# A two-layer GRU with a mixture behind it: r transposed alone, tanh of z as a factor of the state scan, GpSimd on the states

### Which function is being tuned?

```
hg = h @ Whh.T + bhh                  # for each of 1024 steps, 2 layers
r = sigmoid(xr + hr); z = sigmoid(xz + hz)
n = tanh(xn + r * hn)
h = (1 - z) * n + z * h
...
gated = gate * h2 + h2                # gate per batch and feature, from the context
x = x + gated @ W_out.T + b_out
x = x + mixture(x)                    # a shared MLP and 8 experts, top 2, by token
```

### What does the change do?

r is transposed alone (64 columns, PSUM), then n, then z (64 columns, into SBUF); ScalarE takes tanh of r and of z in two activations, the second straight into the scan's factors. The state scan has four elements per unit and not three: n, then h - n, then tanh (h - n) + n, then half of that plus h/2. GpSimd writes the h/2 of each step and layer, copies layer 1's states to the history, and gates four chunks at a time in place.

```
-ELT = 3
+ELT = 4
+ROW = 2 + UB * ELT            # a row has 10 elements, before 7
...
 def dve_turn(v, l, t):
-    v.transpose(turned[l].rearrange("p g i b -> p g b i"),
-                gates[l][p][:, U:3 * U].rearrange("p (g b i) -> p g b i", g=2, i=32)).then_inc(s["turn"], 1)
+    v.transpose(r_pre[l].rearrange("p i b -> p b i"), blocks(gates[l][p][:, 2 * U:3 * U])).then_inc(s["turn"], 1)
     v.transpose(n_first[l][:, :, :, 2].rearrange("p i b -> p b i"), blocks(gates[l][p][:, 0:U])).then_inc(s["for_n"], 1)
+    v.transpose(z_pre[l][:].rearrange("p i b -> p b i"), blocks(gates[l][p][:, U:2 * U])).then_inc(s["turn"], 1)
...
-def dve_keep(v, l, t):
-    v.tensor_scalar(cell_part(factors[l][:], 2), z_th[l][:, own_rows(j)], 0.5, 0.5, ALU.mult, ALU.add).then_inc(s["for_h"], 1)
...
 def dve_h(v, l, t):
     v.wait_ge(s["for_h"], 2 * (j + 1))
-    v.tensor_tensor_scan(step_cells(l, (j + 1) % CH, 0), factors[l][:, 1:OWN], step_cells(l, j), 0.0, ALU.mult, ALU.add)
+    v.tensor_tensor_scan(step_cells(l, (j + 1) % CH, 0), factors[l][:, 2:], step_cells(l, j), 0.0, ALU.mult, ALU.add)
...
-def dve_history(v, at, done):
-    v.tensor_tensor(rows(hist[:, :, at:at + ROWS - B]), rows(held(1)[:, :, B:]), gate.to_broadcast([P, KT, CH - 1, B]), ALU.mult)
-    v.tensor_tensor(rows(hist[:, :, at + ROWS - B:at + ROWS]), rows(held(1)[:, :, 0:B]), gate.to_broadcast([P, KT, 1, B]), ALU.mult)
...
 def act_step(act, l, t):
-    act.wait_ge(s["turn"], j + 1)
-    act.activation(th_cells[l][:, 0:p + 2:p + 1, own, :, 0], turned[l][:, :, own], ACT.Tanh, scale=0.5).then_inc(s["for_n"], 1)
+    act.wait_ge(s["turn"], 2 * j + 1)
+    act.activation(n_second[l][p][:, own, :, 0], r_pre[l][:, own], ACT.Tanh, scale=0.5).then_inc(s["for_n"], 1)
+    act.wait_ge(s["turn"], 2 * j + 2)
+    act.activation(cell_part(factors[l][:], 2), z_pre[l][:, own], ACT.Tanh, scale=0.5)
     act.wait_ge(s["n"], j + 1)
     (tanh of n into the cells as before)
...
+def pool_half(pool, l, t):
+    (waits for the state scan of the step before)
+    pool.tensor_scalar(cell_part(step_rows(l, j), 3), cell_part(step_rows(l, j), 1), 0.5, None, ALU.mult)\
+        .then_inc(sets[l][p]["for_h"], 1)
+def copy_states(pool, to, l, done):
+    pool.tensor_copy(to[:, :, 0:ROWS - B], held(l)[:, :, B:])
+    pool.tensor_copy(to[:, :, ROWS - B:], held(l)[:, :, 0:B]).then_inc(done, 1)
+def gate_history(pool, at, done):
+    for kt in range(KT):
+        for b in range(B):
+            rows = hist[:, kt, at + b:at + TG:B]
+            last = pool.tensor_scalar(rows, rows, gate1[:, kt, b:b + 1], None, ALU.mult)
+    last.then_inc(done, 1)
```

More of the change, by code:

```diff
@@ L21 @@
 LAG = CH + 3
-ELT = 3
-HELD = 1
-ROW = 1 + UB * ELT
-OWN = B * ROW
+ELT = 4
+ROW = 2 + UB * ELT
+STEP = B * ROW
 HS, E, HE = 512, 8, 256
@@ L78, in busy @@
             return at in ((1, 0), ((1 + LAG) % CH, 1))
-        return at in ((12, 0), (2, 0), (LAG % CH, 1))
+        return at in ((12, 0), (2, 0))
     def half(self, name):
@@ L143, in gru_moe_kernel @@
         stage = [sb(f"stage{l}", P, KT, ROWS) for l in range(2)]
-        cells = [sb(f"cells{l}", P, CH * OWN) for l in range(2)]
-        factors = [sb(f"factors{l}", P, OWN) for l in range(2)]
+        cells = [sb(f"cells{l}", P, CH * STEP) for l in range(2)]
+        factors = [sb(f"factors{l}", P, STEP) for l in range(2)]
         n_first = [sb(f"n_first{l}", P, ROWS, UB, 3) for l in range(2)]
-        th_cells = [sb(f"th_cells{l}", P, 3, ROWS, UB, 3) for l in range(2)]
-        z_th = [th_cells[l][:, 0, :, :, 0] for l in range(2)]
-        n_second = [[th_cells[l][:, 1 + p] for p in range(2)] for l in range(2)]
+        z_pre = [sb(f"z_pre{l}", P, ROWS, UB) for l in range(2)]
+        n_second = [[sb(f"n_second{l}_{p}", P, ROWS, UB, 3) for p in range(2)] for l in range(2)]
         x2 = sb("x2", P, KT, TG)
@@ L180, in gru_moe_kernel @@
         ups = [banks[5 + i][:, :].rearrange("p (m n) -> p m n", n=TG) for i in range(2)]
-        turned = [banks[7][:, 2 * ROWS * UB * l:2 * ROWS * UB * (l + 1)].rearrange("p (g i b) -> p g i b", g=2, b=UB) for l in range(2)]
-        n_scan = [banks[7][:, 4 * ROWS * UB + 3 * B * UB * l:4 * ROWS * UB + 3 * B * UB * (l + 1)] for l in range(2)]
+        r_pre = [banks[7][:, ROWS * UB * l:ROWS * UB * (l + 1)].rearrange("p (i b) -> p i b", b=UB) for l in range(2)]
+        n_scan = [banks[7][:, 2 * ROWS * UB + 3 * B * UB * l:2 * ROWS * UB + 3 * B * UB * (l + 1)] for l in range(2)]
         s_ld = sem("s_ld")
@@ L222, in own_rows, with step_rows, step_cells @@
             return slice(B * j, B * j + B)
-        def by_row(ap):
-            return ap.rearrange("p (r x) -> p r x", x=ROW)
         def cell_part(ap, e):
-            return by_row(ap)[:, :, 1 + e:ROW:ELT]
-        def step_cells(l, j, first=1):
-            return cells[l][:, j * OWN + first:(j + 1) * OWN - 1 + first]
+            return ap.rearrange("p (r x) -> p r x", x=ROW)[:, :, 2 + e::ELT]
+        def step_rows(l, j):
+            return cells[l][:, j * STEP:(j + 1) * STEP]
+        def step_cells(l, j, first=2):
+            return cells[l][:, j * STEP + first:(j + 1) * STEP - 2 + first]
         def held(l):
-            return cell_part(cells[l][:], HELD).rearrange("p r k -> p k r")
+            return cell_part(cells[l][:], 1).rearrange("p r k -> p k r")
         def state_tile(l, j, kt):
@@ L375, in dve_n @@
                 .then_inc(s["n"], 1)
-        def dve_keep(v, l, t):
-            p, j = t // CH % 2, t % CH
-            s = sets[l][p]
-            v.tensor_scalar(cell_part(factors[l][:], 2), z_th[l][:, own_rows(j)], 0.5, 0.5, ALU.mult, ALU.add).then_inc(s["for_h"], 1)
         def dve_h(v, l, t):
@@ L389, in dve_h @@
             v.wait_ge(s["for_h"], 2 * (j + 1))
-            v.tensor_tensor_scan(step_cells(l, (j + 1) % CH, 0), factors[l][:, 1:OWN], step_cells(l, j), 0.0, ALU.mult, ALU.add)\
+            v.tensor_tensor_scan(step_cells(l, (j + 1) % CH, 0), factors[l][:, 2:], step_cells(l, j), 0.0, ALU.mult, ALU.add)\
                 .then_inc(s["h"], 1)
-        def dve_history(v, at, done):
-            gate = gate1[:].unsqueeze(2)
-            rows = lambda ap: ap.rearrange("p k (j b) -> p k j b", b=B)
-            v.tensor_tensor(rows(hist[:, :, at:at + ROWS - B]), rows(held(1)[:, :, B:]), gate.to_broadcast([P, KT, CH - 1, B]), ALU.mult)
-            v.tensor_tensor(rows(hist[:, :, at + ROWS - B:at + ROWS]), rows(held(1)[:, :, 0:B]), gate.to_broadcast([P, KT, 1, B]), ALU.mult)\
-                .then_inc(done, 1)
         def dve_slots(v, s0, n, base):
@@ L412, in dve_slots @@
                         turn_xn(v, 0, 1 - p)
-                    dve_keep(v, 0, t0)
                 mixture_at(v, "dve", s, 0, base)
@@ L422, in dve_slots @@
                     dve_n(v, 1, t1)
[L423 to L430, removed]
                 mixture_at(v, "dve", s, 1, base)
@@ L437, in act_step @@
             own = own_rows(j)
-            act.wait_ge(s["turn"], j + 1)
+            act.wait_ge(s["turn"], 2 * j + 1)
             if j == CH - 1 and t < T - 1:
                 act.wait_ge(s["go"], 1)
-            act.activation(th_cells[l][:, 0:p + 2:p + 1, own, :, 0], turned[l][:, :, own], ACT.Tanh, scale=0.5).then_inc(s["for_n"], 1)
+            act.activation(n_second[l][p][:, own, :, 0], r_pre[l][:, own], ACT.Tanh, scale=0.5).then_inc(s["for_n"], 1)
+            act.wait_ge(s["turn"], 2 * j + 2)
+            act.activation(cell_part(factors[l][:], 2), z_pre[l][:, own], ACT.Tanh, scale=0.5)
             act.wait_ge(s["n"], j + 1)
-            n = n_scan[l].rearrange("p (i b e) -> p i b e", i=B, e=3)[:, :, :, 2]
-            act.activation(by_row(cells[l][:, j * OWN:(j + 1) * OWN])[:, :, 1:ROW].rearrange("p i (b e) -> p i b e", e=ELT)[:, :, :, 0::2],
-                           n.unsqueeze(3).to_broadcast([P, B, UB, 2]), ACT.Tanh).then_inc(s["for_h"], 1)
+            n = n_scan[l].rearrange("p (i b e) -> p i b e", i=B, e=3)[:, :, :, 2:]
+            to = step_rows(l, j).rearrange("p (i x) -> p i x", x=ROW)[:, :, 2:].rearrange("p i (b e) -> p i b e", e=ELT)[:, :, :, 0::2]
+            act.activation(to, n.to_broadcast([P, B, UB, 2]), ACT.Tanh).then_inc(s["for_h"], 1)
             if j == 1 and places_biases(t):
@@ L466, in act_slots @@
                 mixture_at(act, "act", s, 1, base)
+        def pool_half(pool, l, t):
+            p, j = t // CH % 2, t % CH
+            if j:
+                pool.wait_ge(sets[l][p]["h"], j)
+            elif t:
+                pool.wait_ge(sets[l][1 - p]["go"], 1)
+                pool.wait_ge(sets[l][1 - p]["h"], CH)
+            pool.tensor_scalar(cell_part(step_rows(l, j), 3), cell_part(step_rows(l, j), 1), 0.5, None, ALU.mult)\
[9 more added lines that the diff above has]
+            last.then_inc(done, 1)
         def pool_slots(pool, s0, n, base):
@@ L474, in pool_slots @@
                     pool.wait_ge(s_mix, B * NTB * KT)
+                if t0 is not None:
+                    pool_half(pool, 0, t0)
                 if j == 0 and s <= T:
```

(26 more changed lines are left out.)

### What does the profiler show before the change?

How to read it: one execution, slowest core, us unless ns; L and a number is a source line. 1 busy time by engine, 2 the same in 40 slices (tenths; PEclk the granted TensorE clock), 3 DMA queues, 4 the chain that set the end, 5 groups by cost and what they waited for, 6 DMA issues and landing times.

```text
span 2358.3 us, 113915 instructions
## 1 busy us (share of the span) xinstructions
PE 2202.2 (93%) x47852; PEld 1354.3 (57%) x47852; DVE 1905.2 (81%) x11446; ACT 853.6 (36%) x4529; POOL 42.6 (2%) x202
## 2 busy tenths in 40 slices
PE   6788999999999999999999999999999999999987
PEld 2344555656556555555656556555565656556555
DVE  3778888888888888888888888888888888888874
ACT  2333333333333333333333333333333333333331
POOL 0000000000000000000000000000000000000000
PEclk9999999999999999999999999999999999999999
DMA  5000000000000000000000000000000000000000
GB/s 202 2 3 3 3 5 3 3 5 3 5 3 3 5 3 6 3 5 3 3 5 3 6 3 3 5 3 5 3 3 5 3 5 3 5 3 3 5 3 7
DMA packets 8450, 21.21 MB, mean 9 GB/s; under 512 B 1264, under 2 KB 5376, under 8 KB 7680
## 3 DMA queue, kind: packets, MB, share of 16 engines
q1 hardware_dynamic: 7936, 13.93, 1.6%
HBM read 11.83 MB, written 2.10 MB: 6 GB/s over the span
## 4 chain that ended last, share of the span: by engine, by line
PE 44%; DVE 34%; ACT 16%; issue 6%; DMA 0%; SPq 0%; DVEq 0%; ACTq 0%
PE bank L311 35%; DVE bank L363 13%; ACT th_cells L441 9%; DVE bank L373 9%; DVE cells L390 8%; PE bank L261 7%; ACT cells L444 6%; PE bank L292 2%; DVE factors L381 1%; DVE hid L599 1%; DVE x L555 0%; DVE hist L397 0%; PE bank L546 0%; DVE hid L587 0%; DVE y L686 0%
## 5 line engine op out<-in xcount | busy, mean ns | idle before, releaser
L311 PE MATMUL bank<-w_h,cells 128*22 128x192 f32 (+4 forms) x32768 | 1763.3, 333 | 143.1 <-DVE cells L390 102.8
L311 PEld LDWEIGHTS bank<-w_h,cells 128*22 128x22 f32 (+4 forms) x32768 | 863.6, 113 | 864.0 <-DVE cells L390 731.9
L441 ACT ACTIVATE th_cells<-bank 128x8 f32<-128x8 f32 x2048 | 373.5, 182 | 941.6 <-DVE bank L363 941.6
L363 DVE STREAM_TRANSPOSE bank<-bank 128x128 f32<-128x128 f32 x2048 | 643.6, 314 | 39.4 <-PE bank L311 38.2
L390 DVE TENSOR_TENSOR_SCAN cells<-factors,cells 128x13 f32<-128x13 f32 x2048 | 379.3, 185 | 220.5 <-ACT cells L444 172.9
L444 ACT ACTIVATE cells<-bank 128x8 f32<-128x8 f32 x2048 | 365.0, 178 | 526.2 <-DVE bank L373 526.2
L365 DVE STREAM_TRANSPOSE n_first<-bank 128x64 f32<-128x64 f32 x2048 | 534.2, 261 | 0.1
L373 DVE TENSOR_TENSOR_SCAN bank<-n_first,th_cells 128x12 f32<-128x12 f32 x2048 | 391.8, 191 | 161.6 <-ACT th_cells L441 1.2
L381 DVE TENSOR_SCALAR factors<-th_cells 128x4 f32<-128x4 f32 x2048 | 329.4, 161 | 0.0
L261 PE MATMUL bank<-x,w_1e 128*32 128x128 f32 x4096 | 201.0, 273 | 0.0
L261 PE MATMUL bank<-hid,w_2e 128*32 128x128 f32 x4096 | 200.0, 273 | 0.4 <-DVE hid L599 0.4
(11 more groups left out here) (83 smaller groups left out, 504.8 us busy)
## 6 DMA issues: line engine op xcount, KB each, us to landing
x_t<-in_x_t SPq DMA_DIRECT2D x4, 512.0 KB, 6.6
w_1e<-in_w_1e SPq DMA_DIRECT2D x1, 2048.0 KB
w_2e<-in_w_2e SPq DMA_DIRECT2D x1, 2048.0 KB
out_y<-y SPq DMA_DIRECT2D x16, 128.0 KB, 2.2
w_x<-in_w_x SPq DMA_DIRECT2D x2, 768.0 KB, 7.7
w_h<-in_w_h SPq DMA_DIRECT2D x2, 768.0 KB, 9.0
w<-in_w SPq DMA_DIRECT2D x3, 512.0 KB
w_in<-in_w_in SPq DMA_DIRECT2D x1, 256.0 KB, 2.6
```

The source lines that it names most:

```text
L311: mm = pe.matmul(gates[l][p][32 * g:32 * g + B * (j + 1), 0:3 * U], state_tile(l, j, kt), w_h[l][:, kt, g, :], start=False, stop=False, ti ...
L363: v.transpose(turned[l].rearrange("p g i b -> p g b i"), gates[l][p][:, U:3 * U].rearrange("p (g b i) -> p g b i", g=2, i=32)).then_inc(s[ ...
L441: act.activation(th_cells[l][:, 0:p + 2:p + 1, own, :, 0], turned[l][:, :, own], ACT.Tanh, scale=0.5).then_inc(s["for_n"], 1)
```

### What were the times without the change?

| what | value |
|---|---|
| time, median of 3 | 2363.77 us |
| profiled execution, its own time / its span | 2360.08 / 2358.3 us |
| TensorE matmul busy | 2202.2 us (93%) |
| VectorE busy | 1905.2 us (81%) |
| ScalarE busy | 853.6 us (36%) |
| GpSimd busy | 42.6 us (2%) |
| granted TensorE clock | 0.999 of full speed |
| chain that ended last | PE 44%, DVE 34%, ACT 16%, issue 6% |
| factor of z (L381, DVE), mean of one, count | 161 ns, 2048 |
| GpSimd copy of 128x4 (L480), mean of one, count | 189 ns, 65 |
| history multiplies (L397 and L398, DVE), mean of one, count | 256 and 153 ns, 65 each |

### What was predicted before the run?

VectorE's turns, with TensorE almost as tight, were taken to bound the kernel: a layer's round falls from 2.20 to near 2.13 us, some 0.07 us over about 1,040 rounds, 73 us off 2363.8, about 2291 us; 8 in 10 between 2266 and 2350.

### Faster or slower?

Faster: a run takes 3.2% less time than it did.

| | median us | lowest to highest | runs |
|---|---|---|---|
| before | 2363.73 | 2363.64 to 2363.95 | 4 |
| after | 2288.73 | 2286.84 to 2289.62 | 4 |

The ratio is 0.9682, 95% interval 0.9665 to 0.9698: the kernel is faster by 75.0 us. The profiled execution after has a span of 2286.9 us, against 2358.3 us before.

A forecast was written before the change was run, and what follows sets the result against it.

The forecast's parts named there:

- The shorter first transpose: Start of each layer's turn on VectorE: tanh of r needs 64 transposed columns, not 128, saving 0.05 to 0.06 us a turn.
- From transpose to state scan: Within a layer's round, the way from first transpose to state scan takes 0.94 us, against 1.00 before.
- Tanh of z: On ScalarE: z's transpose fills VectorE during r's tanh, and tanh of z is done before n's is due.
- The longer state scan: State scan on VectorE: five more elements cost an estimated 0.01 us, set against the gain.
- TensorE takes back part of the gain: A layer's round through its recurrent matmuls averages near 2.13 us, against 2.20 before.
- 0.06 us of signalling: Term of a layer's round, added to the matmuls' 0.24 + 0.84 us and 0.94 us from transpose to scan.
- up to 0.09 us for many rows: Term of a layer's round: up to 0.09 us above 2.08 us with all 32 rows, average near 2.13.
- The price of TensorE: Recurrent matmuls: a layer's round averages near 2.13 us, while VectorE's turn is about 1.055 us.
- VectorE's own turn: From one state scan to the next: about 1.055 us after the change, against 1.10 us before.
- The mixture's operations: On VectorE: they can start earlier once the factor's multiply leaves; no size of its own given.
- GpSimd is not waited for: GpSimd's halving of the state has a whole 2.2 us round for some 0.2 us of work.
- The rival story: GpSimd contention stretches both scans of each turn by 0.04 us, adding 60 us, 2425 us; slower overall had chance 0.18.

### Why was the prediction right, and which terms were off?

- **The shorter first transpose is the main cause, and the state scan's new form is what lets it count.** The prediction said that tanh of r needs 64 columns and not 128, worth 0.05 to 0.06 us of every layer turn, the time from one state scan to the next. The distance from this transpose to the n scan fell from a mean of 0.562 to 0.496 us, 0.066 us. With z and r transposed together again and the rest of the change kept, it was 0.551 us and the kernel took 2415.3 us, more than the 2365.0 of the kernel before beside it; that run also moved the n scan's result to SBUF, worth an estimated 41 us. With the split alone on the kernel before it was 0.495 us, but the kernel took 2339.4 us, since the multiply that makes z's factor then waits for a later tanh of z and stands ahead of the state scan. The whole change took 2288.7 us. Of the 75 us the split alone yields about 26, and about 50 need the rest of the change, above all the multiply gone from VectorE; some 10 of them are the history's multiplies.
- **From transpose to state scan, 0.94 us was forecast; 0.941 was measured**, against 1.003 before. Tanh of z was said to be done before that of n is due: tanh of n starts 0.23 us behind the n scan, as before, so the added activation delays nothing that can be seen.
- **The longer state scan: 0.01 us was estimated, 0.011 was measured** (185 to 196 ns for five more elements). The Trainium skill, "DVE: opcode table, instruction layouts, handler registers and perf-mode slots", section 6, says that the built-in tensor_tensor_scan runs at half throughput. This case's traces agree: five more elements of the scan cost 2.2 ns each, where 64 more columns of a transpose into PSUM cost 60 ns (254 to 314), 0.9 ns each.
- **TensorE takes back part of the gain: right, and the round through it was the term that set the sum.** The forecast added up a layer's round through its matmuls, a signal and the way from transpose to scan to an average of 2.13 us, against 2.20 before. Where one layer runs alone nearly all rounds last 2.09 to 2.16 us, their median is 2.13, against 2.19 before. With both layers a round is 2 x 1.069 = 2.14 us, and it was 2.21. No row stood behind the 0.06 us of signalling nor behind the up to 0.09 us for many rows; the traces show 0.06 from the end of the matmuls to the transpose, and 0.07 us between the shortest and the longest of those rounds.
- **The price of TensorE was mis-sized.** The forecast took VectorE's own turn as 1.055 us, so that TensorE would cost about 0.02 us a round, some 20 us. With half the recurrent product left out the changed kernel took 2226.6 us: the half that went costs it 62 us, of which about 11 fall where one layer runs alone. The turn is then 1.042 us, 0.013 shorter than thought. A transpose held back by the matmuls also lasts longer, 0.27 against 0.24 us, which the forecast did not have.
- **The mixture's operations bring nothing.** It was said that they start earlier once the multiply is gone. From n scan to state scan it is 0.445 us after and 0.441 before, and in the kernel before turns with one such operation on VectorE lasted 1.104 us and turns without 1.103: they were not delaying the state scan. The history's multiplies did, by some 0.10 us (1.20 against 1.10) in 64 turns, about 6 us.
- **GpSimd is not waited for: right in the loop, wrong at the end.** Its 226 ns start about 0.27 us behind the state scan and are needed a round later. But the change also gave GpSimd the copies and the gating of the history, and behind the last state scan the mixture waits for them: its first product starts 2.63 us behind that scan and not 1.00. TensorE's granted clock then reads 0.50 for 6 us, after 2.77 us in which it had nothing to do. Together the end takes 4 us more than before, for which the forecast had no term.
- **The rival story, that GpSimd stretches both scans of each turn by 0.04 us, to 2425 us, did not come, and that was in part luck.** GpSimd's halving runs from 0.27 to 0.50 us behind the state scan, beside the transposes of n and z; these last 261 and 209 ns, and 260 and 209 without it. The n scan starts at about 0.62 us. The forecast had not worked out what would run beside it. Where a scan does fall beside GpSimd it is stretched, and by more than the 0.04 us: 124 n scans beside GpSimd's copies last 0.26 us, the others 0.19.

### What carries over to other kernels?

When two engines alternate in a loop, transpose first what the next engine's next step needs, alone, and let the rest run under that step; then check that nothing which hangs on the late part stands ahead of the loop's next link: here two thirds of the gain would have stayed there. Before counting a shortened link in full, work out the round through the other engine too: here the matmuls' 1.1 us behind each scan came within 0.1 us of binding before, and took back 62 us once VectorE was faster. A run with the other engine's work halved, before and after, shows that price. Work given to an idle engine needs two looks: what runs beside it in the loop, and who waits for it behind the last step, where no other work covers it.

### What did the runs show that was not expected?

- A transpose of 64 columns from PSUM lasts 209 ns into a dense SBUF tile (z), 254 into PSUM (r) and 261 into every third element of an SBUF tile (n): 45 ns lie between the first two, and 60 ns between 64 and 128 columns into PSUM (254 and 314). Whether it is the destination was not tried alone: the r transpose also comes first and can be held back by the matmuls (243 ns with half the product).
- ScalarE takes 33 ns more where it reads SBUF: 210 against 177 ns for tanh of z and of r with four elements each, 212 against 179 for tanh of n. The Trainium skill, "VectorE: DVE Perf Modes", section on the TRN2 errata, has 224 cycles plus the elements from SBUF and 172 from PSUM at 1.2 GHz, an estimated difference of 43 ns; the direction agrees, and the traces' 33 ns decide the size.
- A transpose that starts close behind the modelled end of the matmuls it reads lasts longer, 0.27 against 0.24 us, and the n scan comes later by about as much. Whether the last writes to PSUM hold it was not tried.
